# Second attention's operands: K casts on ScalarE, another order of GpSimd's zeroing, and layer norm applied in the loop of probabilities

### What does this kernel compute?

```python
qkv = x @ w_qkv.T + b_qkv
q, k, v = jnp.split(qkv, [q_dim, q_dim + kv_dim], axis=-1)
...
q = apply_rope(q, 0)
k = apply_rope(k, 0)
...
scores = jnp.einsum('bhqd,bhkd->bhqk', q, k) / math.sqrt(HEAD_DIM)
scores = jnp.where(causal[None, None, :, :], scores, jnp.float32(-1e+20))
attn = jax.nn.softmax(scores, axis=-1)
out = jnp.einsum('bhqk,bhkd->bhqd', attn, v)
...
x = _layernorm(x + _L0_ffn_ref(...), axis=-1)
x = _layernorm(x + _L1_attn_ref(x, ...), axis=-1)
```

### What does the change do?

The zeroing of `Qs` and `Ks` comes first on GpSimd, then the ones of `Vs`, then `Kop`; the counts waited for follow that order. The K operands of tiles 0 to 2 of each batch are cast on ScalarE, after the Q operands of the same tile and before the high parts of the next; those of the last tile stay on VectorE. The layer norm is applied at step 31 of the loop of probabilities.

```diff
+INIT = (1, 4)
+INIT_K = 3
+LN_AT = 31
...
                     pool.wait_ge(s_fdn, NI * B)
-                    nc.gpsimd.memset(f32(Kop[:]), 0.0)
-                    nc.gpsimd.memset(Vs[:, :, :, HD:VW], 1.0).then_inc(s_init, 1)
-                if b:
+                else:
                     pool.wait_ge(s_o, NKV * b)
                     pool.wait_ge(s_on, 4 * b)
...
                 last.then_inc(s_init, 1)
+                if b == 0:
+                    nc.gpsimd.memset(Vs[:, :, :, HD:VW], 1.0).then_inc(s_init, 1)
+                    nc.gpsimd.memset(f32(Kop[:]), 0.0).then_inc(s_init, 1)
...
-                act.wait_ge(s_init, b + 2)
+                act.wait_ge(s_init, INIT[b])
...
+                def k_operands(t):
+                    u = 5 * (b * T + t) + 4
+                    act.wait_ge(s_init, INIT_K)
+                    act.wait_ge(s_tq, u + 1)
+                    src = ps[:, ob + u % 4, :].rearrange("p (a q) -> p a q", a=4)
+                    for s in range(2):
+                        last = nc.scalar.activation(Kop[HR * s:HR * s + HR, s::2, t * P:(t + 1) * P],
+                                                    src[HR * s:HR * s + HR], ACT.Identity)
+                    last.then_inc(s_ek, 1)
...
                     if t:
                         q_operands(t - 1)
+                        k_operands(t - 1)
...
-                dve.wait_ge(s_init, b + 2)
+                dve.wait_ge(s_init, INIT[b])
...
                 def k_operands(t):
                     u = 5 * (b * T + t) + 4
+                    dve.wait_ge(s_init, INIT_K)
                     dve.wait_ge(s_tq, u + 1)
...
-                    if t:
-                        k_operands(t - 1)
-                    if t == 2:
-                        ln_apply(last_key, last_x, last_x)
...
+                    if i == LN_AT:
+                        ln_apply(last_key, last_x, last_x)
```

### What did one profiled run look like?

One profiled execution on the slowest core, in us unless ns is written; L12 is line 12 of the kernel. 1 busy time (PEld: TensorE's weight loads), 2 busy tenths in 40 slices (PEclk: granted clock), 3 DMA queues, 4 the chain that ended last, 5 costly groups with the idle time before them and its releaser, 6 DMA issues. The chain is left out here.

```text
span 716.5 us, 8697 instructions
## 1 busy us (share of the span) xinstructions
PE 644.1 (90%) x3256; PEld 477.0 (67%) x3256; DVE 457.7 (64%) x758; ACT 342.3 (48%) x570; POOL 84.5 (12%) x135
## 2 busy tenths in 40 slices
PE   4889999999999999987798899868988799899896
PEld 3667888888888888876354448754554477587574
DVE  3687725333645333579887846888876979673855
ACT  3655554333443333334065681530757645965840
POOL 2120000000000000121222341102333400000000
PEclk9999999999999999989999999998999899899899
DMA  7702223322132232000000030000000040132121
GB/s 264 262 1 84 93 89 98 117 93 88 58 119 89 88 96 94 1 0 1 2 3 4 6 145 1 1 0 3 2 3 4 1 148 31 44 118 75 53 80 59
DMA packets 14710, 45.06 MB, mean 63 GB/s; under 512 B 3144, under 2 KB 3656, under 8 KB 14160
## 3 DMA queue, kind: packets, MB, share of 16 engines
q1 hardware_dynamic: 14672, 44.57, 18.3%
HBM read 42.20 MB, written 2.10 MB: 62 GB/s over the span
## 5 line engine op out<-in xcount | busy, mean ns | idle before, releaser
L753 ACT ACTIVATE Pt<-ps 128x512 f32<-128x512 f32 (+1 forms) x176 | 85.7, 566 | 33.5 <-PE ps L1591 26.6
L1370 PE MATMUL ps<-XTh,fwh 128*128 128x512 f32 x224 | 88.3, 394 | 0.0
L1371 PE MATMUL ps<-XTh,fwl 128*128 128x512 f32 x224 | 88.3, 394 | 0.0
L1372 PE MATMUL ps<-XTl,fwh 128*128 128x512 f32 x224 | 88.3, 394 | 0.0
L1144 DVE TENSOR_REDUCE mtok<-ps 128x2 f32<-128x1024 f32 x64 | 68.1, 1084 | 25.0 <-PE ps L1545 24.1
L868 DVE TENSOR_TENSOR fwl<-raw,fwh 128x1536 fp32r<-128x1536 f32 x28 | 49.2, 1756 | 44.2 <-ACT fwh L592 44.0
L582 POOL TENSOR_SCALAR_AFFINE_SELECT Pt<-Pt 128x256 f32<-128x256 f32 (+1 forms) x96 | 49.3, 518 | 110.6 <-ACT Pt L753 110.5
L1091 DVE TENSOR_TENSOR hh<-sg,ps 128x512 f32<-128x512 f32 x28 | 19.3, 688 | 60.2 <-PE ps L1372 60.1
L592 ACT ACTIVATE hhi<-hh 128x512 fp32r<-128x512 f32 x28 | 17.7, 633 | 82.2 <-DVE hh L1091 82.2
L592 ACT ACTIVATE fwh<-raw 128x1536 fp32r<-128x1536 f32 x28 | 41.6, 1486 | 25.0 <-PE ps L1372 25.0
L1542 PE MATMUL ps<-Kop,Qop 128*128 128x384 f32 (+1 forms) x128 | 43.1, 420 | 10.4 <-DVE mtok L1144 6.0
(11 more groups left out here) (275 smaller groups left out, 1373.5 us busy)
## 6 DMA issues: line engine op xcount, KB each, us to landing
raw<-in_w_ffn SPq DMA_DIRECT2D x28, 768.0 KB, 4.3
raw<-in_w_moe SPq DMA_DIRECT2D x32, 256.0 KB, 2.7
raw<-in_w_qkv SPq DMA_DIRECT2D x5, 768.0 KB, 4.4
xT<-in_xT SPq DMA_DIRECT2D x2, 1024.0 KB, 8.9
xs<-in_x SPq DMA_DIRECT2D x2, 1024.0 KB, 10.2
raw<-in_w_o SPq DMA_DIRECT2D x4, 512.0 KB, 3.4
out<-xs SPq DMA_DIRECT2D x8, 256.0 KB, 2.6
bo<-in_bo SPq DMA_DIRECT2D x2, 256.0 KB, 6.4
```

Source lines behind the costliest of these rows:

```text
L753: nc.scalar.activation(Pt[gg % 2][:, UO[u] + a * w:UO[u] + (a + 1) * w], ps[:, EXP_BANK[n_u], 0:w], ACT.Exp, scale=SCALE1).then_inc(s_p, 1)
L1370: mm(out, lh, rh, start=first, stop=False)
L1371: mm(out, ll, rh, start=False, stop=False)
L1372: return mm(out, lh, rl, start=False, stop=last)
```

### How long did it take before?

| what | us |
|---|---|
| median of 3 runs | 713.91 (712.23 to 715.27) |
| the profiled execution's own time | 718.24 |
| its span in the trace | 716.5 |
| busy: PE, DVE, ACT, POOL | 644.1, 457.7, 342.3, 84.5 |
| stretch 317 to 333 (batch 0, tiles 1 to 3): PE, DVE, ACT busy | 14.37, 14.66, 9.05 of 16 |
| stretch 333 to 343 (end of batch 0's operands): PE, DVE, ACT busy | 6.16, 8.32, 3.88 of 10 |
| granted clock in those two | 0.94, 0.83 |

### What did the forecast say?

VectorE was taken to pace the making of the second attention's operands, in a ring with ScalarE and TensorE. From 713.9 us, less 3.2 (batch 0) and 1.7 (batch 1), plus 0.5 left over: 709.5 us, range 706 to 713.5.

### What happened to the run time?

The edit saved 0.94% of the run time.

| | before | after | ratio of the times, 95% interval |
|---|---|---|---|
| median of 17 runs each | 713.26 us (709.04 to 717.18) | 706.4 us (700.33 to 711.38) | 0.9906 (0.9877 to 0.9935) |
| a later pair, 23 and 12 runs | 712.26 us (707.67 to 718.85) | 709.9 us (702.02 to 711.46) | 0.9948 (0.9913 to 0.9984) |
| profiled execution: own time, span | 718.24, 716.5 | 709.33, 707.6 | |

The kernel is faster: by the ratio, which is estimated over the runs and need not be the quotient of the medians, by 6.7 us in the first comparison (0.94% of 713.26) and 3.7 in the second (0.52% of 712.26); by the medians, 6.9 and 2.4. The intervals overlap. The times of one kernel scatter over some 10 us, so the traces are needed to see what the edits did.

The account below looks back on a forecast made before the run.

Parts of the forecast that it names:

- The start: Start of batch 0: with Qs and Ks zeroed first, the projection releases VectorE's first addition at about 305.85, 1.2 us gained.
- Tile 1: Operands, tile 1: nothing gained from the K casts; ScalarE's own cast ahead of the high parts delays them some 0.8 us.
- Tiles 2 and 3: From tile 2 VectorE limits; tile 3's low parts come 3.2 us earlier in batch 0 (start included), 1.7 in batch 1.
- 1.92 us of layer norm go from tile 2: Operands, from tile 2 on: VectorE, there really the limit, is relieved of 1.92 us of layer norm.
- The layer norm in the loop: Loop of probabilities: the layer norm's 2.1 us mostly vanish in idle time; perhaps 0.5 us left over.
- The way to slower: Casts on ScalarE delay six tiles' high parts by 1.1 us each, 6.6 against 1.2 gained: 719.3; chance of slower 0.06.

Follow-up runs that it names:

- the single parts' ratios: Each alone, against the kernel before: K casts of tiles 0 to 2 on ScalarE 0.9944, layer norm at step 31 0.9976, GpSimd's zeroing order 0.9973.

### Why was the prediction right?

The prediction said 709.5 us against 713.9, a gain of 4.4. Measured were 706.4 against 713.26 and, in a later pair, 709.9 against 712.26: gains of 6.9 and 2.4 us by the medians, 6.7 and 3.7 by the ratios. The direction was right, and so was the sum of the parts; that the time came out this near to 709.5 is partly luck, since one kernel's time moves by as much as the gain with the place of TensorE's low clock.

**Main cause.** The kernel became faster mainly because six K casts left VectorE for ScalarE. With these casts alone moved the kernel took 708.86 us against 712.75 (ratio 0.9944, interval 0.9921 to 0.9967). The making of the operands, from a batch's first bias addition to its first maximum of whole rows, took 35.25 us with the casts on VectorE and between 32.5 and 33.2 with them on ScalarE where TensorE's transposes ran slow (16 of them in 2.2 us or more, not 2.0) in the same tile (0), and 36.03 against 34.1 to 34.2 where they did in tile 1 (the first number of each pair is from the kernel in which only GpSimd's order was changed). That is 1.8 to 2.7 us a batch, twice.

**The start: right.** Predicted 1.2 us from GpSimd zeroing Qs and Ks first, since the projection would then release VectorE. Measured 1.10 in the trace (5.52 to 4.42 us from the residual addition to the bias addition), and the same 4.42 with that order alone.

**Tile 1: right.** Predicted was no gain, because ScalarE makes the high parts while VectorE casts. From the bias addition, the low parts of tile 1 began 13.88 us later before and after (320.94 - 307.06 and 317.39 - 303.51); VectorE's 1.38 us of cast, with 0.32 of waiting behind it, became 1.61 of waiting. That ScalarE's own cast would delay the high parts by 0.8 did not hold where the transposes of tile 0 ran at full clock: in the trace after, they began 0.04 us behind the end of the rotation, as before. Where those transposes ran slow it could hold: in batch 1 of a second execution of the changed kernel the low parts of tile 1 began 14.58 us behind the bias addition, 0.70 later. With the casts on VectorE they began at 13.88 even with tile 0 slow.

**Tiles 2 and 3: right in the sum, wrong in one term.** Predicted was that the low parts of tile 3 come 2.0 us earlier in batch 0 (beside the start) and 1.7 in batch 1, both from the 1.92 us of layer norm leaving tile 2 and the cast of 1.38 leaving tile 3's way to the early maxima. Counted from the bias addition they came 1.74 and 1.05 earlier in the two profiled executions (30.14 to 28.40, 29.45 to 28.40), and 1.82 and 2.02 earlier than in the kernel with GpSimd's order alone where the same tile's transposes ran slow in both (30.22 to 28.40, 29.44 to 27.42). The step "1.92 us of layer norm go from tile 2" counted a gain that the casts alone already give: with them moved and the layer norm still in tile 2, the time from tile 1's low parts to tile 2's fell from 7.93 us to 6.43 in batch 1. That the sum came out is luck in this term.

With the layer norm put back into tile 2 and all else changed, it ended at 322.93 us, exactly when ScalarE's last high part did, and the operands took 32.54 and 33.24 us, as the whole change's 32.54 and 33.23 in an execution with the same slow tiles. Alone, with the casts on VectorE, moving the layer norm did count in the trace: the low parts of tile 2 began 19.93 us behind the bias addition instead of 22.50 (batch 0), and the operands fell from 36.80 and 36.86 us to 35.08 and 35.01 with the same tiles slow; the kernel's time, at 0.9976 (0.995 to 1.0002), was not clear of noise. The two edits relieve the same wait in tile 2, and what goes beyond it only uncovers ScalarE.

In tile 3 some 1.2 of the cast's 1.38 us counted (7.63 to 7.64 us from tile 2's low parts to tile 3's, 6.41 to 6.42 with the casts moved and the layer norm in tile 2), since the early maxima stand right behind it. In the times the layer norm's share stays open: with it back in tile 2 the ratios to the kernel before were 0.9936 and 0.9984, against 0.9906 and 0.9948 for the whole change, 2.1 and 2.6 us, with overlapping intervals, and on one chip 5 of 12 runs of the whole change took 702.02 to 704.32 us while none of the 12 with the layer norm back was below 708.09.

**The layer norm in the loop: cheaper than said.** Predicted 0.5 us left over; measured 0.00 in batch 0 (66.12 us of loop both times) and 0.17 in batch 1 (60.23 to 60.40), where it took the place of a wait of 2.00 us for a DMA. With the layer norm back in tile 2 that stretch took 60.40 and 60.22 us, so even the 0.17 need not be its own. So the move neither cost nor, beside the casts, gained anything that the traces show.

**The way to slower: it did not come.** Six casts were feared to delay each tile's high parts by 1.1 us. The operands became shorter in every comparison at the same slow tiles, and the only delay seen in tile 1 was 0.2 to 0.7 us, behind slow transposes of tile 0.

**What was not foreseen: the place of the low clock.** One of the operands' tiles always ran its transposes slowly, and which one moved the stretch by 1 to 1.7 us in the same kernel (32.54 and 34.22 in two executions). On top, the first maxima behind it were sometimes slow too (32.63 us at a granted clock of 0.74 against 29.21 at 1.00). Between the two profiled executions of the changed kernel, spans 707.6 and 702.6 us, the operands and maxima make 4.6 of the 5.0 us (1.68 + 0.97 + 3.41 - 1.46). Such swings of one kernel are as large as the gain itself, so the single parts' ratios (0.9944, 0.9976, 0.9973) cannot be added to a tenth of a per cent.

One more part of the gain may hang on the clock: with the casts on VectorE, TensorE waited 2.31 us (2.59 with the layer norm moved) for an early maximum just ahead of tile 3's transposes, and these were slow in four stretches of six (the two with GpSimd's order alone were the exceptions); with the casts on ScalarE the wait was 1.09 to 1.17, and they were slow in none of ten. In the kernel before, batch 1, that cost some 1.6 us (36.86 against 35.25 with tile 3 at full speed). Between the two profiled executions 2.45 of the 5.24 us gained in the operands lie there, behind the last low parts. The link is argued from this count, not isolated.

### What carries over to other kernels?

Two engines that hand a tile to and fro form a ring: work taken off one counts only up to the moment at which the other is ready, so two edits that relieve the same wait are worth little more than one, and the trace of one edit alone shows how much room is left (here 1.92 us of layer norm fitted into it in tile 2). Before a share of a microsecond is credited to an edit, look for a stretch that no edit touched: here it moved by 1.6 us with the clock, and only comparisons at the same place of the slow matmuls were steady, to 0.04 us.

### What did the runs show of the hardware?

- TensorE's 16 Q transposes behind a wait of about 2.1 us took 1.97 us in one tile and 2.4 to 3.6 in another of the same kernel. The granted clock was 0.50, the lower of the two levels (1.2 and 2.4 GHz), for 7 us in the first maxima of one execution and 1.00 throughout them in another. A wait of the same length was followed by a fall one time and not the next; what decides was not isolated. The Trainium skill, "TensorE: Matmul & The Clock Gate", Part 1, says that one kernel meets a different number of slow matmuls from run to run; the traces agree (tile 0: 1.97 us and 2.40 us for the same transposes in two executions of the changed kernel).
- ScalarE casts a tile's two 64x512 halves of K from PSUM in 1.21 us, VectorE in 1.38.
- Half the partitions did not make ScalarE's cast shorter: one copy of 128x512 from PSUM took 0.60 us in the changed kernel, one of 64x512 took 0.59.
- Loading ScalarE's table for the square root took 1.28 us; in batch 0 of the changed kernel the load began 0.02 us after the cast ahead of it had ended, and the square root 1.30 us after the load had begun. The Trainium skill, "ScalarE: Activation LUTs", section "What ACT_TABLE_LOAD costs", adds about 1380 ns of drain to such a load; no such gap shows on either side of this one.
